# The last batch's tail in two halves, with idle matrix products and a new merge table

### What does this kernel compute?

```python
x = x + xattn0(layernorm(x), ctx)                  # 16 heads
x = x + ffn0(layernorm(x))                         # 8 experts, all computed, 2 weighted in
# second layer
c_t = topk_attention(x, ctx)                       # 4 heads, top 32 of 77
h = layernorm(x)*(1+gate*scale_in) + gate*shift_in
y = irfft(rfft(h) * Kf) + h*D_skip                 # per stretch of 64 rows
y = y*(1+gate*scale_out) + gate*shift_out
xt = x + y
xt = xt + gelu(layernorm(xt) @ W1 + b1) @ W2 + b2
x = x + layernorm(xt)
x = x + int8_matmul(layernorm(x), rhs) * scales    # rows scaled by their absolute maximum
```

### What does the change do?

For the last batch alone the tail's steps from idft on come twice: once for tiles 0 and 2 (stream O) and once for tiles 1 and 3 (the new stream Z), each with half the columns, its own semaphore counts and its own store. A new stream W has 14 steps at the beginning and 14 at the end, each of two idle products of 128x256 whose result nobody reads; a dependence puts the first 14 ahead of the first expert product in the list and the others behind the last. ORDER is written anew, for all streams and so for all engines.

```diff
+LAST = B - 1
+def half_steps(b, h):
+    ffn, out, quant = (k + (str(h) if b == LAST else "") for k in ("ffn", "out", "quant"))
+    return [("idft", b, h), ("s4_out", b, h), ("ln_stats", b, ffn),
+            ("ln_apply", b, ffn), ("norm_T", b, ffn), ("ffn_up", b, h), ("ffn_down", b, h),
+            ("ln_stats", b, out), ("ln_apply", b, out), ("ln_stats", b, quant), ("ln_apply", b, quant),
+            ("quant", b, h), ("quant_T", b, h), ("quant_mm", b, h)]
 def tail_steps(b):
+    return [("dft", b, 0), ("spectrum", b, 0)] + half_steps(b, 0)
+def part(b, i):
+    h = half_of(b, i)
+    if h is not None:
+        return slice(h, T, 2)
+    return slice(0, T) if i not in TEXT else slice(TEXT.index(i) * HT_, (TEXT.index(i) + 1) * HT_)
...
 ORDER = """
-S H2 S H4 K F H6 F4 H K3 H15 K H K2 H6 K9 H2 K H3 E6 K2 E3 H3 E3 K E H E2 H K2 E K H C E5 K E2 H E H C E6 H C H2 E2
+S H2 S H4 K H K W H F4 W9 F H3 K H K H K2 H14 K2 H2 W H3 K H K2 H2 K5 H2 W2 H K W H2 E8 K2 H E2 H E4 H E K H2 K3 C E
...
-E T2 C E5 T4 E8 T C E2 O T E O C O E O C O E11 U4 O U E C2 T3 O T O E6 C E8 O E4 C T C O T E2 T O2 C U T2 U4 T5 O T3
-O T2 O T4 O T5 O20
+E8 T E5 O C T2 U E T E T E C E6 O E T2 E T E O3 E O2 U C E2 U2 C E6 U2 E O T C T E2 T2 C O2 E8 C E7 O C T O E T E2 O
+E C2 O T U T2 U4 W T7 O T2 O T O T6 O T2 W T O3 W O2 W8 O4 Z O3 W Z4 O Z O3 Z W2 Z O Z2 O Z2 O Z O Z
 """
...
+    if kind == "warm":
+        return [("setup_k", 0, 0)] if b == 0 else [("moe_up", B - 1, (HN - 1, E8 - 1, HC - 1))]
+    if kind == "moe_up" and i == (0, 0, 0) and b == 0:
+        return [("norm_T", b, "moe"), ("warm", 0, WARM - 1)]
...
+WARM, WARM_MM = 14, 2
+def warm_steps():
+    return [("warm", b, n) for b in (0, B - 1) for n in range(WARM)]
...
+                if kind == "warm":
+                    if b == 0:
+                        pe.wait_ge(w_in, 16)
+                    else:
+                        pe.wait_ge(moe_h_ready, HC * HN * E8 * B)
+                    for n in range(WARM_MM):
+                        pe.matmul(moe_h[n % 2][:, 0:HS], W[:, 0:P], W[:, 0:HS], start=True, stop=True)
...
-                    for half in range(2):
+                    for half in range(2)[part(b, i)]:
                         for r in range(4):
                             y = (YR if r < 2 else YI)[:, r % 2, :, :]
                             mm = pe.matmul(dst[:, half * 2 * D:(half + 1) * 2 * D], FI[:, r, half * P:(half + 1) * P], y,
...
+                        else:
+                            pe.matmul(dst[:, 0:HS], vc("w1f")[:, c * P:(c + 1) * P], xnT["ffn"][:, i * HS:(i + 1) * HS],
+                                      start=True, stop=True).then_inc(full, 1)
```

More of the change, by code:

```diff
@@ new lines, in tail_steps, with half_of, norm_of, turn @@
+def tail_steps(b):
+    return [("dft", b, 0), ("spectrum", b, 0)] + half_steps(b, 0)
+def half_of(b, i):
+    if b < LAST or i in TEXT or i in ("attn", "moe"):
+        return None
+    return int(i[-1]) if isinstance(i, str) else i
+def norm_of(i):
+    return i if i in TEXT else i.rstrip("01")
+def turn(b, i):
+    return b + 1 + (half_of(b, i) or 0)
+def part(b, i):
[3 more added lines that the diff above has]
+    return slice(0, T) if i not in TEXT else slice(TEXT.index(i) * HT_, (TEXT.index(i) + 1) * HT_)
@@ new lines @@
+ORDER = """
+S H2 S H4 K H K W H F4 W9 F H3 K H K H K2 H14 K2 H2 W H3 K H K2 H2 K5 H2 W2 H K W H2 E8 K2 H E2 H E4 H E K H2 K3 C E
+C E9 K H2 E2 C E C H E5 H K H E H K E3 K E2 C E2 K H2 C H E2 H E2 H E H C E3 H E11 H C E U2 H8 U C H6 E H3 U E H U E
+H2 E H C T E H E7 C E2 H2 E5 T H C E4 H E2 C T H E2 H2 E3 H E2 C H E6 H E C H2 E3 H C E3 T H E2 H2 C E H E U2 E8 C
+E2 T2 E4 U C H E2 H E H E2 C U2 E H T E3 C H E5 C T2 E10 H C H T3 H2 T2 H2 E H8 T2 H2 C H T H2 T4 E2 H T H2 T E H E5
+T C T2 E6 C E2 H E4 T E4 H T H C U H U E2 H2 C O E3 U E4 H2 E3 U O C H3 O E C E3 O3 U H E2 H E H E6 C2 H2 E5 C E3 U2
@@ new lines @@
+T E3 O H2 E2 C U T E3 H E2 H E H E3 T2 U H T O C E T C O3 T E2 T H E8 C E T H2 T E3 T H T E T H E2 C O C E T H5 T H4
+E7 T E3 T2 C T U T E3 T H E O T H3 T2 H T E H T H E2 H C2 H O E9 C E4 H2 T O E4 C T E H E C U E U H O E4 C H2 O H2 O
+E7 U C E U E2 T3 E2 C O T H E8 U2 C E3 T3 E T C U E4 T E T E3 U E C O T O E11 C T O U T2 E T C O E2 T O E T2 C T2 O2
+E8 T E5 O C T2 U E T E T E C E6 O E T2 E T E O3 E O2 U C E2 U2 C E6 U2 E O T C T E2 T2 C O2 E8 C E7 O C T O E T E2 O
+E C2 O T U T2 U4 W T7 O T2 O T O T6 O T2 W T O3 W O2 W8 O4 Z O3 W Z4 O Z O3 Z W2 Z O Z2 O Z2 O Z O Z
@@ L191, in unit_at, with tiles_of @@
     return m // (HN * E8), (m // E8 % HN, m % E8)
-def tiles_of(kind):
-    return range(TEXT.index(kind) * HT_, (TEXT.index(kind) + 1) * HT_) if kind in TEXT else range(T)
+def tiles_of(b, i):
+    return range(T)[part(b, i)]
 def needed(step, former):
     kind, b, i = step
+    if kind == "warm":
+        return [("setup_k", 0, 0)] if b == 0 else [("moe_up", B - 1, (HN - 1, E8 - 1, HC - 1))]
+    if kind == "moe_up" and i == (0, 0, 0) and b == 0:
+        return [("norm_T", b, "moe"), ("warm", 0, WARM - 1)]
+    if kind in HALVED and half_of(b, i) == 1:
+        first = (kind, b, 0 if i == 1 else i[:-1] + "0")
+        return [first] + ([former] if former is not None else [("spectrum", b, 0)])
     if kind == "smax":
@@ L269, in needed @@
     return [former] if former is not None else []
+HALVED = {s[0] for s in half_steps(LAST, 1)}
+WARM, WARM_MM = 14, 2
+def warm_steps():
+    return [("warm", b, n) for b in (0, B - 1) for n in range(WARM)]
 def streams():
@@ L277, in streams @@
         "O": [s for b in range(B) for s in tail_steps(b)],
+        "Z": half_steps(LAST, 1),
         "T": [s for b in range(B) for s in text_steps(b)],
@@ L280, in streams @@
         "K": kernel_steps(),
+        "W": warm_steps(),
         "F": film_steps(),
@@ L700, in _ @@
                 if kind == "quant_mm":
-                    sp.wait_ge(out_ready, b + 1)
-                    sp.dma_start(out[b].rearrange("(t p) d -> p t d", p=P), FO[:]).then_inc(out_stored, 16)
-            sp.wait_ge(out_stored, 16 * B)
+                    sp.wait_ge(out_ready, turn(b, i))
+                    r = part(b, i)
+                    sp.dma_start(out[b].rearrange("(t p) d -> p t d", p=P)[:, r], FO[:, r]).then_inc(out_stored, 16)
+            sp.wait_ge(out_stored, 16 * (B + 1))
         @block.tensor
@@ L711, in transpose4 @@
                 ready()
-                for t in tiles_of(i):
-                    mm = pe.transpose(dst[0:width, t * P:(t + 1) * P], src(t), ident)
+                name = i if kind == "norm_T" else "attn"
+                for n, t in enumerate(tiles_of(b, name)):
+                    o = n if half_of(b, name) is not None else t
+                    mm = pe.transpose(dst[0:width, o * P:(o + 1) * P], src(t), ident)
                 mm.then_inc(full, 1)
@@ L759, in _ @@
                     transpose4(kind, b, i, lambda t: normed(k, b)[:, t, :],
-                               lambda: pe.wait_ge(ln_out[k], b + 1))
+                               lambda: pe.wait_ge(ln_out[norm_of(k)], turn(b, k)))
                 if kind == "q_proj":
@@ L920, in _ @@
                         if c == 0:
-                            emptied(pe, "norm_T", b, "ffn")
-                        pe.matmul(dst[:], vc("w1f")[:, c * P:(c + 1) * P], xnT["ffn"][:], start=True, stop=True)\
-                          .then_inc(full, 1)
+                            emptied(pe, "norm_T", b, "ffn" if b < LAST else "ffn" + str(i))
+                        if b < LAST:
+                            pe.matmul(dst[:], vc("w1f")[:, c * P:(c + 1) * P], xnT["ffn"][:], start=True, stop=True)\
+                              .then_inc(full, 1)
+                        else:
+                            pe.matmul(dst[:, 0:HS], vc("w1f")[:, c * P:(c + 1) * P], xnT["ffn"][:, i * HS:(i + 1) * HS],
+                                      start=True, stop=True).then_inc(full, 1)
                 if kind == "ffn_down":
@@ L926, in _ @@
                     for c in range(HC):
-                        emptied(pe, "ffn_up", b, 0, c)
-                    for t in range(T):
+                        emptied(pe, "ffn_up", b, i, c)
+                    for t in range(len(tiles_of(b, i))):
+                        o = t + (i * HT_ if b == LAST else 0)
                         for c in range(HC):
-                            mm = pe.matmul(dst[:, t * P:(t + 1) * P], GL[:, c, t * P:(t + 1) * P],
+                            mm = pe.matmul(dst[:, t * P:(t + 1) * P], GL[:, c, o * P:(o + 1) * P],
                                            vc("w2f")[:, c * D:(c + 1) * D], start=(c == 0), stop=(c == HC - 1))
@@ L934, in _ @@
                     dst, full = free_for(pe, kind, b, i)
-                    pe.wait_ge(q_int, b + 1)
-                    for t in range(T):
-                        mm = pe.transpose(dst[:, 0:S // 2].bitcast(BF16)[:, t * P:(t + 1) * P], qb[:, t, :], identb[:])
+                    pe.wait_ge(q_int, turn(b, i))
+                    for n, t in enumerate(tiles_of(b, i)):
```

(124 more changed lines are left out.)

20 lines of the change are left out of this document (4 added, 16 removed).

### What does the profiler show before the change?

One profiled execution on the slowest core, in us unless ns is written; L12 is line 12 of the kernel. 1 busy time (PEld: TensorE's weight loads), 2 busy tenths in 40 slices (PEclk: granted clock), 3 DMA queues, 4 the chain that ended last, 5 costly groups with the idle time before them and its releaser, 6 DMA issues.

```text
span 583.8 us, 8713 instructions
## 1 busy us (share of the span) xinstructions
PE 464.1 (80%) x2757; PEld 350.5 (60%) x2763; DVE 436.5 (75%) x1746; ACT 266.1 (46%) x546; POOL 146.2 (25%) x214
## 2 busy tenths in 40 slices
PE   5456523688999999999999999999999998534560
PEld 4121113477865898886678973889698886313330
DVE  4387997684646778976876898887998899995326
ACT  4415671476355556544466455445655445210120
POOL 4422570545110023020014300221223403141100
PEclk9997765598999999999999999999999999857685
DMA  7806700001200001000000200000000000000000
GB/s 179 156 1 194 223 1 1 0 2 25 31 3 1 1 2 39 16 3 2 1 1 2 55 3 2 18 2 1 2 1 2 20 1 1 1 0 20 1 0 18
DMA packets 16159, 15.02 MB, mean 26 GB/s; under 512 B 1194, under 2 KB 14258, under 8 KB 16114
## 3 DMA queue, kind: packets, MB, share of 16 engines
q1 hardware_dynamic: 16114, 14.47, 10.5%
HBM read 9.15 MB, written 1.05 MB: 17 GB/s over the span
## 4 chain that ended last, share of the span: by engine, by line
PE 66%; DVE 24%; issue 4%; ACT 3%; POOL 1%; DMA 1%; POOLq 0%; SPq 0%; DVEq 0%
PE moe_h L851 19%; PE moe_y L863 19%; PE side L806 4%; PE side L904 3%; PE side L914 3%; PE side L922 2%; PE side L930 2%; PE side L892 2%; DVE area L1311 2%; DVE xn_head L1211 2%; PE side L713 2%; PE side L775 2%; DVE TOP L1301 1%; PE side L878 1%; DVE area L1502 1%
## 5 line engine op out<-in xcount | busy, mean ns | idle before, releaser
L1056 ACT ACTIVATE HT<-moe_h,W 128x256 f32<-128x256 f32 x256 | 116.1, 473 | 109.2 <-PE moe_h L851 108.8
L851 PE MATMUL moe_h<-xnT_moe,W 128*128 128x256 f32 x512 | 139.9, 390 | 1.3 <-ACT xnT_moe L997 0.8
L863 PEld LDWEIGHTS moe_y<-W,HT 128*128 128x128 f32 x1024 | 132.6, 193 | 10.0 <-issue 3.5
L863 PE MATMUL moe_y<-W,HT 128*128 128x128 f32 x1024 | 135.9, 277 | 0.0
L851 PEld LDWEIGHTS moe_h<-xnT_moe,W 128*128 128x128 f32 x512 | 88.5, 194 | 20.0 <-issue 10.1
L806 PE MATMUL side<-PT,VP 128*72 128x512 f32 x80 | 45.1, 652 | 5.7 <-ACT PT L1036 5.6
L1287 DVE SCALAR_TENSOR_TENSOR X<-moe_y,RW,X 128x128 f32<-128x128 f32 x128 | 38.7, 344 | 11.3 <-PE moe_y L863 10.6
L1311 DVE MATCH_REPLACE8 area<-TOP,area 128x77 f32<-128x77 f32 x192 | 40.6, 224 | 0.0
L1605 POOL TENSOR_TENSOR area<-area 128x128 f32<-128x128 f32 x16 | 7.4, 463 | 97.8 <-ACT area L1079 97.8
L1036 ACT ACTIVATE PT<-side 128x512 f32<-128x512 f32 x40 | 23.4, 593 | 17.7 <-PE side L791 9.6
L1301 DVE MAX8 TOP<-area 128x8 f32<-128x77 f32 x192 | 31.3, 226 | 0.0
(11 more groups left out here) (318 smaller groups left out, 866.9 us busy)
## 6 DMA issues: line engine op xcount, KB each, us to landing
W<-in_w SPq DMA_DIRECT2D x8, 512.0 KB, 8.2
QA<-Q SPq DMA_DIRECT2D x24, 128.0 KB, 3.8
X<-in_x SPq DMA_DIRECT2D x4, 256.0 KB, 6.6
out_dram<-FO SPq DMA_DIRECT2D x4, 256.0 KB, 2.3
KM<-area SPq DMA_DIRECT2D x6, 160.0 KB, 5.4
V<-in_vpack SPq DMA_DIRECT2D x1, 579.0 KB, 7.6
area<-in_r2pack SPq DMA_DIRECT2D x1, 576.0 KB, 6.3
area<-in_gpack SPq DMA_DIRECT2D x1, 576.0 KB, 8.4
```

The source lines that it names most:

```text
L851: pe.matmul(moe_h[n % 2][:, 0:HS], W1[:, e, c * P:(c + 1) * P], xnT_moe[:, b % 2, h * HS:(h + 1) * HS], start=True, stop=True).then_inc(mo ...
L863: mm = pe.matmul(moe_y[m % 2][:, t * P:(t + 1) * P], HT[:, m % 2, c, t * P:(t + 1) * P], W2[:, e, c, :], start=(c == 0), stop=(c == HC - 1))
L1056: act.activation(HT[:, m % 2, c, :], moe_h[n % 2][:, 0:HS], ACT.Relu, bias=wc("b1")[:, e * HC + c:e * HC + c + 1]).then_inc(moe_h_ready, 1)
```

### How long did it take before?

| | |
|---|---|
| median of 3 runs | 586.14 us (585.93 to 587.5) |
| profiled execution | 585.57 us, span 583.8 us |
| PE (matrix products) | busy 464.1 us, 80% |
| DVE (vector) | busy 436.5 us, 75% |
| ACT, POOL | busy 266.1 and 146.2 us |
| PE busy 175 to 450 us | 74.95 of 75, 99.56 of 100, 98.96 of 100 us |
| last expert product | about 488 us |
| tail of the last batch | 526.5 us to the end |

### What happened to the run time?

New time over old: 0.9547, so faster.

The changed kernel takes 559.84 us (four runs, 558.65 to 560.73) where the kernel before took 586.08 us beside it: a ratio of 0.9547, interval 0.9529 to 0.9565, or 26.2 us. The profiled execution took 558.65 us, with a span of 556.8 us (583.8 before).

A forecast was written before the change was run, and what follows sets the result against it. The prediction took the kernel's end to be bound by a chain of engines waiting in turn, not by one engine; 586.1 - 12.4 (tail) - 1.5 (start), nothing for the middle, = 572.2 us, range 566 to 579.

The forecast's parts named there:

- The direction: Whole kernel: the change was forecast to make it faster, chance 0.91; within 0.3% 0.03, slower 0.06.
- the tail: Last batch, inverse transform to last vector operation: clock and halves shorten it from 41.4 to 29 us, 12.4 us saved.
- At the start ... a few idle products just ahead save perhaps 1.5 us: First expert products, at a granted clock of 0.57: idle products just ahead of them save perhaps 1.5 us.
- the inverse transform, the FFN's first product and its gelu: Last batch's tail, first half: at the high clock about 1.9, 1 and 2 us; 11.8 us become about 5.
- The idle products' price: Behind the last forward transform: sixteen at 0.45 us need 7.2 us at the low clock, 3.6 or less at the high.
- The feared slower case: Before the first attention scores: eighteen idle products (8 us) and new stalls delay experts by 16 us; about 590 us; slower 0.06.
- The middle: Where TensorE is full: the same work in another order, given nothing.

### Why was the prediction wrong?

The direction was right and the tail was sized nearly right (10.7 us on a stretch for which 12.4 were forecast); the time, 559.84 us against a forecast of 572.2 (566 to 579), was missed because the start was hardly looked at.

- **The 26.2 us have two main causes: the new order of the set-up, ahead of the first expert product (9.3 and 13.5 us in two tests, 12.2 us by the traces), and the halves of the last batch's tail (8.9 us).** With the new order of the first 64 steps alone, in the kernel before, the time fell from 585.9 to 576.7 us and the first expert product came at 97.4 instead of 109.3 us. With the old order of these steps put back into the changed kernel (less its first idle products) the time rose from 560.31 to 573.85 us. With the tail made whole again the time rose from 559.84 to 568.78 us.
- **"At the start ... a few idle products just ahead save perhaps 1.5 us": the step that failed.** As a price of the idle products it was right: the first twelve instructions of the expert products took 3.63 us instead of 5.37, and without the first 28 idle products the time did not change measurably (560.31 us). But it was put down as all that the start could give, and the start gave 12.2 us. The prediction took the granted clock as the start's only loss, did not look at VectorE there, and counted the rewritten order as a danger alone. In the kernel before, VectorE is busy 15.6 of 16 us from 77 to 93 us, and the chain to the experts runs through it.
- **What made the start slow was VectorE and GpSimd working at the same time.** Ahead of the experts the convolution kernel is set up in four parts; each gives VectorE seven operations on angles and four wider ones, and GpSimd a chain of seven. Beside GpSimd's operations VectorE's instructions took 1.43, 2.02 and 2.71 us that take 0.69, 0.49 and 0.69 us alone; the seven of the third part 11.5 us instead of 3.9, the four normalizations just ahead of the experts 4.46 instead of 1.11. In the kernel before, VectorE worked without a wait from the start of the second part (63.83 us) to a reciprocal of the attention (93.09 us), 29.3 us; with most of GpSimd's part of the set-up left out and the order as before, the same stretch took 16.4 us, the four normalizations took 1.11 us, and the first expert product came at 94.2 us. That is shown, with the order left alone.
- **What the new order did about it.** It leaves only the second part beside GpSimd (8.56 us for its seven angle operations, which take 3.9 us alone) and puts GpSimd's next seven operations where VectorE mostly waits or reads PSUM, the memory of TensorE's results. The reciprocal then starts at 84.20 instead of 93.09 us, 8.9 us earlier, and the normalizations take 3.35 us less: together the 12.2 us by which the first expert product comes earlier. The 4.65 us still lost in the second part did not set the pace any more: VectorE was done with the third part at 81.12 us and then waited 3.09 us for TensorE, whose chain with ScalarE ended last there.
- The Trainium skill, "SBUF — State Buffer", section "SBUF: two separate sides", says that VectorE and GpSimd share a pair of ports as an exclusive lock: of a GpSimd operation and a VectorE operation in a 2-port mode, or one with two inputs in SBUF if GpSimd's reads SBUF, whichever starts first holds the pair for its whole instruction while the other is fully blocked. This trace agrees: the VectorE operation on two SBUF inputs that started 0.24 us behind the start of a GpSimd operation of 2.40 us lasted 2.71 us (the 2.16 us left of GpSimd's and its own 0.69 would make 2.85), and the 3.36 us reciprocal from PSUM was not lengthened. GpSimd pays too: one of its 1.33 us operations took 1.80 us when VectorE's had just begun.
- **The tail: 12.4 us forecast, 10.7 us measured** from the start of the inverse transform to the end of the last vector operation (41.4 us before, 30.7 after, 29 forecast), 11.3 us to the end of the span. Ahead of that stretch 2.0 us were won and 1.1 lost, so that from the last expert product to the end it is 12.2 us (95.3 before, 83.1 after). The halves alone are worth 8.9 us. With the tail whole, the idle products shortened the stretch behind the inverse transform's start from 44.2 to 41.6 us; but with the halves, leaving the last 28 out cost 2.3 us with overlapping intervals, and 0.8 us by the traces. Three pairs of them stand in the chain that ends last, at 1.71, 1.71 and 1.42 us, and eat most of what the clock gives. The forecast let the inverse transform, the FFN's first product and its gelu shrink from 11.8 to about 5 us by the clock: the first half of the inverse transform took 1.98 us as forecast (1.9), but the first half of the FFN's first product took 3.10 us instead of 1, at a granted 0.72, after TensorE had waited 2.2 us for a normalization; with gelu and a pair of idle products behind it that made 6.7 us.
- **The idle products' price was misread.** The forecast divided 5.38 us by twelve and took 0.45 us for a product at the low clock. The twelve are instructions: each f32 product shows as two (56 idle products as 112). The sixteen behind the forward transform took 7.07 us at the high clock, not 3.6, and ended 0.48 us before the inverse transform could start. They still fit, so the sum did not suffer.
- **The feared slower case did not come about.** The forecast feared the eighteen idle products in front of the first attention scores. They ran from 31.4 to 39.3 us, when TensorE had nothing else: the scores stood behind a product that waited for VectorE's set-up until 44.5 us, and without the first idle products they began no earlier (45.3 us, against 44.8 with them).
- **The middle, from the first to the last expert product, was put at nothing and gave 2.6 us**, of which 1.7 is the clock of the first expert products.

What stays open: the same order of the start measured 9.3 us in one kernel and 13.5 us in the other, with intervals of some 3 and 5 us to each side; whether the two differ is not settled.

### What carries over to other kernels?

Before forecasting a new order of work, compare the shortest and the longest time of the same instruction in the same shape. A factor of two to four between them meant here that another engine was in its way, and an order that kept the two apart was worth as much as the halved tail or more. Read every stage that an edit can move, not only the one that it names: with the new order of the start alone, the 11.9 us won at the first expert product were still won at the last. Idle products that hold a clock belong where the engine is waiting anyway; those that stood in the chain here cost 4.8 us, and the last 28 together gained 0.8 us by the traces.

### What did the runs show of the hardware that was not expected?

In the kernel before, the same line of VectorE over the same shape varied by factors of 4.1 and 2.7, in nanoseconds shortest, middle and longest:

```profile
L1490 DVE TENSOR_SCALAR area<-area,C x4: 486/824/2016, 56.4 to 107.9; 128x512 f32<-128x512 f32 x4
...
L1502 DVE TENSOR_TENSOR area<-area,C x4: 1212/1225/3245, 59.8 to 121.9; 128x1024 f32<-128x1024 f32 x4
```

With GpSimd's operations cut to a thirty-second of their columns, though as many as before, the same lines were at 0.49 and 1.22 to 1.24 us throughout the part ahead of the experts: so what mattered was how long GpSimd's operations ran, not how many there were. An f32 matrix product of 256 columns shows as two instructions, of 0.22 us each at a granted clock of 1.00 (7.07 us for 32) and of 0.45 us each at 0.57 (5.38 us for 12).
